# One block for spikes, routing, experts and results, with new round orders, GpSimd roots and longer register loads

## Chip, cores and metric

The kernel runs on one core of one Trainium2 chip. The metric is the device time of one execution in microseconds, as the median of several runs.

## What is computed

The input x has 8 batches of 128 channels and 32 x 32 positions, so 1024 tokens of 128 numbers per batch. Three layers follow each other:

```python
# layer 0: softmax attention, 8 heads of 16, with a residual
x = softmax(q @ k.T / 4) @ v @ w_out + b_out + tokens
# layer 1a: spiking attention on normalized tokens
z = (t - mean) / sqrt(var + 1e-5)
s_q, s_k, s_v = z @ Wq.T >= .25, z @ Wk.T >= .25, z @ Wv.T >= .3
t = t + (causal(s_q @ s_k.T) > .1) @ s_v
# layer 1b: one of 8 experts for each token
z = (t - mean) / sqrt(var + 1e-5)
e = argmax(softmax(z @ Wr + br))
t = t + gelu(z @ W1[e] + b1[e]) @ W2[e] + b2[e]
```

The counts of layer 1a are whole numbers. Experts are 128 to 512 to 128.

## The kernel before

The program runs in four stages, each of which opens a block of its own: five instruction streams, one for each engine, which all meet at the block's end.

**Attention** (`attention_kernel`) fills the first two thirds. It leaves the tokens in SBUF as t_all, 64 tiles of 128 tokens by 128 channels, with each token's mean and variance in mv_a. The change doesn't touch it.

**Middle** (`middle_kernel`, L862 to L1389) makes the spikes, the masks, the counts and the routing. TensorE's results go to a ring of six PSUM banks. `round_jobs` writes out the order of the jobs of a round r by hand, and the list STAGE strings the rounds together. PLACE gives each job its place in the ring, TAKEN says who must have read a bank before it is filled anew. Each engine walks the same list and does its share. In round r stand:

- "mask" (10 jobs) and "diag" (2): scores of batch r, from spike rows. ScalarE turns mask banks to 0 or 1 with Sign (L1164), VectorE those on the diagonal (L1259).
- "spike" (4) and "spike_v" (2): projections of batch r + 1, which VectorE compares with the thresholds (L1242, L1250).
- "turn" (2): transposes of the normalized rows z of batch r + 2, copied by ScalarE (L1154). z is made by GpSimd for four tiles of a batch (L986) and by ScalarE for four (L1172).
- "count" (2): masks times value spikes of batch r, added to t_all by VectorE (L1268).
- "turn2" (2) and "logit": batch r - 1, normalized anew to z_all, transposed (L1052) and multiplied by Wr (L1111, L1113).
- "sum": running numbers of the experts' tokens of batch r - 1 (L1125, L1127).

The order of the scores is given by SCORES:

```python
SCORES = [("diag", 0)] + [("mask", i) for i in range(6)] + [("diag", 1)] + [("mask", i) for i in range(6, len(MASKS))]
```

Beside the ring VectorE makes the statistics of batch r - 1 ahead of the first diagonal (`statistics`, L1276 to L1284), ScalarE the square root (`root2`, L1184, which has its function table loaded each time), VectorE reciprocal and shift ahead of the second diagonal (`inverse2`, L1289, L1291), and ScalarE eight normalized tiles after the eighth mask (`z2_of`, L1178). The expert is chosen by VectorE in eight steps, each of which waits for the one before (`choose`, L1304 to L1313), between the two counts. `positions` (L1321 to L1325) gives each token a row in DRAM, and GpSimd scatters the rows of z_all, with the token's number in column 128, into rows_in by eight indirect DMAs a batch (`scatter`, L993). At the end `table` makes, for 71 slots of up to 128 tokens, the expert, the start of its weights and the row; SyncE fills the experts' last tiles up with empty rows (L960, L961).

**Experts** (`expert_kernel`, L1392 to L1541) go through the 71 slots. SyncE loads a slot's rows (L1439) at most eight ahead. TensorE transposes them (L1458), makes the hidden layer (L1466) from weights that VectorE copies out (`weights_of`, L1515, L1516), ScalarE applies Gelu (L1502), TensorE makes the output (L1475), VectorE adds b2 (L1526), and GpSimd scatters the 128 rows to rows_tok by the token's number (L1446). A slot's expert, weight start and row are read into registers, four slots at a time (GROUP = 4), by SyncE (L1429), TensorE (L1485) and VectorE (L1531, six registers, since results come two slots late).

**Results** (`result_kernel`, L1544 to L1603): when all scatters have landed, SyncE and ScalarE read rows_tok back in 16 DMAs of 256 KB (L1557), VectorE multiplies and adds to t_all (L1569), TensorE transposes (L1579), ScalarE copies (L1591), SyncE writes out (L1600).

Of the kernel before, what the change touches and what calls it, by code (L numbers as in the profile page):

```python
# [4 lines left out]
F32 = mybir.dt.float32  # L5
# [12 lines left out]
P = 128  # L18
KT = N // P
# [782 lines left out]
SCORES = [("diag", 0)] + [("mask", i) for i in range(6)] + [("diag", 1)] + [("mask", i) for i in range(6, len(MASKS))]  # L802
# [8 lines left out]
def round_jobs(r):  # L811
# [47 lines left out]
POOL_Z = 4  # L859


def middle_kernel(nc, sb, psum, sem, w_raw, s_raw, wr, br, t_all, z_all, mv, ident, rows_in, tails, p_max, gain, slot_expert,  # L862
# [10 lines left out]
    std2 = sb("std2", [P, TILES], F32)  # L873
# [18 lines left out]
    col = [sb(f"col{i}", [P, KT], F32) for i in range(4)]  # L892
# [32 lines left out]
    s_std2 = sem("m_std2")  # L925
    s_rstd2 = sem("m_rstd2")
    s_shift2 = sem("m_shift2")
    s_z2 = sem("m_z2")
# [7 lines left out]
    N_CONST = 11  # L936
# [12 lines left out]
    with nc.Block() as block:  # L949
        @block.sync  # L950
        def _(sp):
            sp.dma_start(w_r[:, :], wr).then_inc(s_w, 16)
            sp.dma_start(b_r[:, :, :], br.unsqueeze(0).unsqueeze(0).broadcast_to([1, KT, E])).then_inc(s_w, 16)
            load_weights(sp)
            sp.wait_ge(s_cut, 4)
            sp.dma_start(rows_in[E * REGION:E * REGION + (FILLERS - E) * P, :].rearrange("(i p) c -> p i c", p=P),
                         tails[:, E:FILLERS, :]).then_inc(s_tail, 16)
            for e in range(E):
                sp.wait_ge(s_pos, B + 1)
                row = sp.value_load(tail_row[0:1, e:e + 1], min_val=0, max_val=E * REGION - P)  # L960
                sp.dma_start(rows_in[bass.ds(row, P), :], tails[:, e, :]).then_inc(s_tail, 16)  # L961

        @block.gpsimd
        def _(pool):
            def fill(ap, value):
                pool.memset(ap, value).then_inc(s_c, 1)
# [722 lines left out]
```

## Time and profile before

| | us |
|---|---|
| median of 3 runs | 1243.26 |
| lowest, highest | 1242.04, 1245.73 |
| the profiled execution | 1240.29 |
| its span | 1238.5 |

Busy in that span: TensorE 1094.5 us (88%), VectorE 877.3 (71%), ScalarE 806.8 (65%), GpSimd 307.6 (25%). Times in the rows are microseconds from the start of the span, unless marked ns. PE is TensorE, PEld its weight load, DVE VectorE, ACT ScalarE, POOL GpSimd, SP SyncE; a q behind the name is that engine's instruction queue or DMA queue. The bracket at the end of a timeline row is the time that the engine stood idle before it, with what ended the wait. "L1059" is a line of the kernel before. A busy share over the span mixes stages with different limits.

### The profile page before, as it was taken

What the parts mean: (1) busy time and instruction counts of PE and PEld (TensorE: products, weight loads), DVE (VectorE), ACT (ScalarE), POOL (GpSimd) and SP (SyncE); (2) the same over time, 40 slices, a digit from 0 to 9 for tenths busy, and PEclk for the clock granted to TensorE, in tenths of its full rate; (3) what the DMA queues carried; (4) which work ended last, traced back from release to release, by engine and by line L of the source; (5) the groups of instructions that cost most, each with busy time, mean ns of one, the idle gap of its engine ahead of it and who ended that gap; (6) DMA issues with size and microseconds to landing.
All of it is one profiled execution on the core that took longest, in us unless ns stands there. A gap on an engine that the chain in (4) does not pass through costs nothing. (4 is left out here: it accounts for less than half of the span.)

```text
span 1238.5 us, 23604 instructions
## 1 busy us (share of the span) xinstructions
PE 1094.5 (88%) x8048; PEld 537.0 (43%) x8048; DVE 877.3 (71%) x1988; ACT 806.8 (65%) x1732; POOL 307.6 (25%) x375
## 2 busy tenths in 40 slices
PE   5999999999999999999999999988877653898974
PEld 2123333333333333333333333335645443888873
DVE  4899879879879878988988988516565633444435
ACT  2177777777777777777877877865756541455542
POOL 4131041041041032022113100104354333444440
PEclk7699999999999999999999999998889855999996
DMA  5528028018108206405504600006000001222219
GB/s 128 106 70 158 1 60 150 27 34 171 25 2 179 48 1 143 85 2 105 123 2 92 120 2 2 18 1 169 19 26 27 24 28 54 62 62 61 62 46 272
DMA packets 73355, 85.52 MB, mean 69 GB/s; under 512 B 15656, under 2 KB 57256, under 8 KB 71704
## 3 DMA queue, kind: packets, MB, share of 16 engines
q1 hardware_dynamic: 64248, 72.65, 27.1%
q0 software_dynamic: 4320, 8.89, 2.0%
q10 hardware_dynamic: 4672, 2.49, 0.9%
q8 instruction: 68, 1.11, 0.4%
q14 instruction: 47, 0.39, 0.1%
HBM read 57.08 MB, written 26.65 MB: 68 GB/s over the span
## 5 line engine op out<-in xcount | busy, mean ns | idle before, releaser
L730 DVE TENSOR_REDUCE neg_half<-slot 128x1 f32<-128x512 f32 x1024 | 633.8, 682 | 101.5 <-PE slot L505 84.1
L644 ACT ACTIVATE probs<-ring 128x512 f32<-128x512 f32 x1024 | 528.7, 603 | 135.1 <-PE ring L514 132.6
L514 PE MATMUL ring<-stack_q,stack_k 50*128 50x512 bf16 (+1 forms) x2048 | 419.2, 382 | 2.0
L556 PE MATMUL acc<-probs,v_sb 128*32 128x512 f32 x2048 | 272.7, 605 | 0.1
L514 PEld LDWEIGHTS ring<-stack_q,stack_k 50*128 50x128 bf16 (+1 forms) x2048 | 151.9, 93 | 257.1 <-issue 109.3
L507 PE MATMUL slot<-twin_k,twin_q 48*128 48x512 bf16 x512 | 182.7, 391 | 20.4 <-DMA twin_q<-parts_dram 12.3
L505 PE MATMUL slot<-stack_k,stack_q 48*128 48x512 bf16 x512 | 162.1, 392 | 2.8 <-DVE neg_half L730 2.8
L1502 ACT ACTIVATE hid_t<-ps_h,b_of 128x128 f32<-128x128 f32 x284 | 80.9, 368 | 79.5 <-PE ps_h L1466 74.6
L424 POOL CAST m_parts<-neg_max 128x16 bf16<-128x16 f32 x32 | 6.3, 196 | 380.2 <-DVE neg_max L736 380.2
L1446 POOL DMA_INDIRECT rows_tok<-y,x_in x71 | 71.1, 1001 | 99.2 <-DVE y L1526 99.2
L1466 PE MATMUL ps_h<-xt,w_of 128*128 128x128 f32 x568 | 78.2, 282 | 17.6 <-DVE w_of L1516 16.6
L507 PEld LDWEIGHTS slot<-twin_k,twin_q 48*128 48x128 bf16 x512 | 47.5, 93 | 95.1 <-DVE neg_half L730 73.0
L993 POOL DMA_INDIRECT rows_in<-z_all,pos x64 | 62.7, 980 | 100.8 <-DVE pos L1325 76.5
L1466 PEld LDWEIGHTS ps_h<-xt,w_of 128*128 128x128 f32 x568 | 70.6, 196 | 21.0 <-DVE w_of L1516 19.4
L1475 PE MATMUL ps_y<-w_sb,hid_t 128*128 x568 | 75.8, 277 | 0.4 <-ACT hid_t L1502 0.4
L1475 PEld LDWEIGHTS ps_y<-w_sb,hid_t 128*128 128x128 f32 x568 | 69.8, 194 | 0.6 <-issue 0.6
L556 PEld LDWEIGHTS acc<-probs,v_sb 128*32 128x32 f32 x2048 | 40.3, 108 | 58.0 <-issue 52.0
L1164 ACT ACTIVATE mask<-bank 128x512 bf16<-128x512 f32 (+1 forms) x80 | 33.5, 465 | 45.4 <-PE bank L1075 43.3
L440 POOL CAST parts<-full 128x512 bf16<-128x512 f32 x28 | 17.1, 610 | 149.6 <-ACT full L687 149.6
L1526 DVE TENSOR_TENSOR y<-ps_y,b_sb 128x128 f32<-128x128 f32 x71 | 20.5, 289 | 40.1 <-PE ps_y L1475 38.6
L471 POOL TENSOR_SCALAR xr<-xr,b_sum 128x1024 f32<-128x1024 f32 x8 | 22.8, 2844 | 94.2 <-DMA xr<-in_x 94.2
L1515 DVE COPY b_of<-b_sb 128x4 f32 x71 | 11.9, 167 | 39.9 <-issue 22.2
(161 smaller groups left out, 1146.3 us busy)
## 6 DMA issues: line engine op xcount, KB each, us to landing
parts_dram<-parts SPq DMA_DIRECT2D x30, 384.0 KB, 5.7
stack_k<-parts_dram SPq DMA_DIRECT2D x16, 384.0 KB, 6.2
stack_q<-parts_dram SPq DMA_DIRECT2D x32, 192.0 KB, 7.5
x_in<-rows_in SPq DMA_DIRECT2D x71, 64.5 KB, 1.9
xp<-in_x SPq DMA_DIRECT2D x8, 512.0 KB, 4.6
stack_k<-parts_dram SPq DMA_DIRECT2D x16, 256.0 KB, 3.8
xr<-in_x SPq DMA_DIRECT2D x8, 512.0 KB, 4.5
out<-out_t SPq DMA_DIRECT2D x16, 256.0 KB, 2.1
```

Source lines behind the costliest of these rows:

```text
L505: return pe.matmul(out[:, :], stack_q[u % STACK_BUFS][rows, qhalf, h, cols], stack_k[u % STACK_BUFS][rows, h, HALF:N], start=True, stop=True)
L507: return pe.matmul(out[:, :], twin_q[u % TWIN_BUFS][:, qhalf, h, cols], twin_k[u % TWIN_BUFS][:, h, :], start=True, stop=True)
L514: return pe.matmul(out[:, :], stack_k[s % STACK_BUFS][rows, h, kt * P:(kt + 1) * P], stack_q[s % STACK_BUFS][rows, half, h, :], start=star ...
L556: mm = pe.matmul(acc[32 * h:32 * h + 32, :], v_sb[s // G % 2][:, kt, s % G * HG + h, :], probs[:, j % PROBS, h, :], start=(kt == 0), stop= ...
L644: act.activation(probs[:, j % PROBS, h, :], ring[n % S_BANKS][:, :], ACT.Exp).then_inc(s_empty[n % S_BANKS], 1)
L730: dve.tensor_reduce(neg_half[q % 2][:, half, k:k + 1], slot[n % M_BANKS][:, :], AX.X, ALU.max, negate=True).then_inc(m_empty[n % M_BANKS], 1)
L993: pool.indirect_dma_start(rows_in, bass.IndirectOffsetOnAxis(ap=pos[:, t:t + 1], axis=0), z_all[:, t, :], None).then_inc(s_sent, 16)
L1164: act.activation(mask[b % 2][:, m, lo:hi], bank_of(job)[:, 0:hi - lo], ACT.Sign).then_inc(s_taken["act"], 1)
L1446: pool.indirect_dma_start(rows_tok, bass.IndirectOffsetOnAxis(ap=x_in[:, s % X_RING, C:C + 1].bitcast(U32), axis=0), y[:, s % Y_RING, :], ...
L1466: mm = pe.matmul(ps_h[s % 2][:, k * P:(k + 1) * P], w1_of[:, s % 2, k * P:(k + 1) * P], xt[:, s % 2, :], start=True, stop=True)
L1475: mm = pe.matmul(ps_y[s % 2][:, 0:C], hid_t[:, s % 2, k * P:(k + 1) * P], w2_flat[:, bass.ds(start + k * C, C)], start=(k == 0), stop=(k = ...
L1502: last = act.activation(hid_t[:, s % 2, k * P:(k + 1) * P], ps_h[s % 2][:, k * P:(k + 1) * P], ACT.Gelu, bias=b1_of[:, s % 2, k:k + 1])
```

## The change

Middle, experts and results become functions that return their five streams (`middle_stage`, `expert_stage`, `result_stage`), and one block runs them one behind the other on each engine:

```diff
         with ExitStack() as ctx:
-            middle_kernel(nc, *allocators(ctx), w_raw, s_raw, ...)
-        with ExitStack() as ctx:
-            expert_kernel(nc, *allocators(ctx), ...)
-        with ExitStack() as ctx:
-            result_kernel(nc, *allocators(ctx), z_all, t_all, gain, ident, rows_tok, s_told, out)
+            middle, bank, zt, zt2, all_taken = middle_stage(...)
+            expert, all_up = expert_stage(...)
+            result = result_stage(...)
+            with nc.Block() as block:
+                @block.sync
+                def _(sp):
+                    middle[0](sp)
+                    expert[0](sp)
+                    result[0](sp)
...
```

The experts use the ring's six banks and the middle's zt2 for hid_t and y; the results use four banks and zt. Before its first transpose TensorE waits until all banks of the ring are read (`all_taken`), and before the results until all xt and Gelu are done (`all_up`). VectorE now waits for the table before it loads the slots' experts, as the block's end did before.

The order of a round:

```diff
-SCORES = [("diag", 0)] + [("mask", i) for i in range(6)] + [("diag", 1)] + [("mask", i) for i in range(6, len(MASKS))]
+SCORES = [("mask", i) for i in range(4)] + [("diag", 0)] + [("mask", i) for i in range(4, 7)] + [("diag", 1)]
+SCORES += [("mask", i) for i in range(7, len(MASKS))]
...
             if i % 2 and spikes:
                 jobs.append(spikes.pop(0))
+            if i == 5 and r >= 2:
+                jobs.append(("sum", r - 2, None))
+        jobs.append(("count", r, 0))
     jobs += spikes
-    if r >= 1:
-        jobs += [("turn2", r - 1, j) for j in range(2)]
     if r + 2 < B:
         jobs += [("turn", r + 2, j) for j in range(2)]
     if r >= 1:
+        jobs += [("turn2", r - 1, j) for j in range(2)]
+    if 0 <= r < B:
+        jobs.append(("count", r, 1))
+    if r == B:
+        jobs.append(("sum", r - 2, None))
+    if r >= 1:
         jobs.append(("logit", r - 1, None))
-    if 0 <= r < B:
-        jobs += [("count", r, j) for j in range(2)]
-    if r >= 1:
+    if r == B:
         jobs.append(("sum", r - 1, None))
```

VectorE's work in a round r moves with it: at the first mask it chooses the experts of batch r - 2, with one of the eight statistics of batch r - 1 issued behind each choosing step ahead of that step's wait, and then makes the variances:

```diff
+            def step(instruction, beside=lambda: None):
                 steps[0] += 1
                 instruction.then_inc(s_v, 1)
+                beside()
                 dve.wait_ge(s_v, steps[0])
...
+        def choose_and_spread(r):
+            if r >= 2:
+                choose(r - 2, lambda k: spread(r - 1, k))
+            else:
+                for k in range(KT):
+                    spread(r - 1, k)
+            variances(r - 1)
```

Ahead of the first diagonal it makes the shift and four of the batch's eight normalized tiles (`normal2`), ScalarE the other four behind the last mask. GpSimd makes the inverse root from the variance in one instruction, and its other work is reordered; from batch 3 on ScalarE makes all eight tiles of z, one behind each of the first eight masks of a round:

```diff
+        def inverse_root(b):
+            cols = slice(b * KT, (b + 1) * KT)
+            pool.wait_ge(s_var2, b + 1)
+            pool.tensor_tensor(rstd2[:, cols], var2[:, cols], power[:, :], ALU.pow).then_inc(s_rstd2, 1)
...
-            for b in range(3, B):
-                z_of(b)
...
-                if b >= 4:
-                    scatter(b - 4)
-            for b in range(B - 4, B):
-                scatter(b)
+        for r in range(1, B + 1):
+            inverse_root(r - 1)
+            if r >= 3:
+                scatter(r - 3, range(4, KT))
+            if r >= 2:
+                scatter(r - 2, range(4))
+        scatter(B - 2, range(4, KT))
+        scatter(B - 1, range(KT))
```

Register loads and rows:

```diff
-    GROUP = 4
+    GROUP = 24
...
-            count_up(z_all[:, :, C].bitcast(I32), [[P, TILES]], 0, 1)
+        count_up(z_all[:, :, C].bitcast(I32).rearrange("p (n q) -> p n q", q=4), [[HALF, 2 * B], [1, 4]], 0, 4)
...
-                          rows_tok[4 * n * P:(4 * n + 4) * P, :].rearrange("(t p) c -> p t c", p=P)).then_inc(s_back[n], 16)
+                      rows_tok[4 * n * P:(4 * n + 4) * P, :].rearrange("(p q) c -> p q c", q=4)).then_inc(s_back[n], 16)
```

With it a token's number is such that the four rows of rows_tok that one partition reads back lie side by side.

## Rows read from the trace of the kernel before

**Rows 1.** Windows, the full rounds: us, each engine's busy us, PEclk, DMA share, GB/s.

```profile
859.39:1003.68 144.29, 109.04 (x801) 80.09 (x799) 80.63 (x297) 89.22 (x195) 56.97 (x62) 0.88 0.07 23
```

**Rows 2.** Waits of PE in the rounds: waiter, releaser, us in total, times, longest.

```profile
PE bank L1075 <- DVE diag L1259: 13.6, 7, 3.3
PE bank L1052 <- ACT z_all L1178: 7.5, 8, 2.3
PE ps_sum L1125 <- DVE chosen L1313: 6.5, 5, 1.7
PE ps_logit L1111 <- ACT zt L1154: 3.9, 3, 2.2
PE bank L1052 <- issue: 2.6, 5, 0.9
```

**Rows 3.** Timeline of all engines, end of routing to the first expert slot.

```profile
1032.50 0.95 POOL L993 DMA_INDIRECT rows_in<-z_all,pos  x1 [0.30 <-issue]
...
1039.71 1.93 SPq L1439 DMA_DIRECT2D x_in<-rows_in  x4
...
1041.73 0.45 PE L1458 MATMUL ps_x<-ident,x_in 128*128 128x128 f32 x1 [20.35 <-DMA x_in<-rows_in]
```

**Rows 4.** Timeline, expert stage's scatters and the first read-back.

```profile
1049.85 1.03 POOL L1446 DMA_INDIRECT rows_tok<-y,x_in  x1 [16.39 <-DVE y L1526]
...
1103.01 1.05 POOL L1446 DMA_INDIRECT rows_tok<-y,x_in  x1 [0.84 <-DVE y L1526]
...
1202.77 0.96 POOL L1446 DMA_INDIRECT rows_tok<-y,x_in  x1 [0.62 <-DVE y L1526]
1209.95 2.67 SPq L1557 DMA_DIRECT2D z_all<-rows_tok  x4
```

**Rows 5.** Register loads by line: count, ns min/median/max, first and last start.

```profile
L960 SPq TENSOR_LOAD <-tail_row x8: 263/268/487, 1022.7 to 1030.7; - x8
...
L1429 SPq TENSOR_LOAD <-slot_row x18: 219/302/805, 1039.0 to 1183.1; - x18
...
L1531 DVEq TENSOR_LOAD <-slot_expert x18: 597/1420/1535, 1039.0 to 1192.2; - x18
...
L1532 DVEq FUSED_REGOPS  x18: 139/157/198, 1039.7 to 1193.4; - x18
```

**Rows 6.** DMA issues: queue, count, us to landing.

```profile
rows_tok<-y,x_in POOLq DMA_INDIRECT x71, 2.2
```

**Rows 7.** Windows, weight loads and read-back, columns as in rows 1.

```profile
841.00:846.00 5.00, 5.00 (x12) 2.33 (x11) 1.76 (x3) 1.10 (x3) 4.45 (x13) 0.70 1.04 340
846.00:850.00 4.00, 4.00 (x33) 3.35 (x32) 3.02 (x5) 1.30 (x3) 1.23 (x2) 1.00 1.06 290
...
1214.50:1220.50 6.00, 4.07 (x16) 2.83 (x16) 6.00 (x23) 0.57 (x2) 0.00 (x0) 0.59 1.19 294
```

**Rows 8.** Timeline of DVE, last routing: start, us, line, operation.

```profile
1005.48 1.64 DVE L1276 BATCH_NORM_STATS2 stats<-t_all 128x6 f32<-128x128 f32 x8
1007.15 0.64 DVE L1280 BATCH_NORM_AGGREGATE mv<-stats 128x2 f32<-128x6 f32 x8
...
1018.01 0.23 DVE L1297 TENSOR_REDUCE col<-ps_logit 128x8 f32<-128x64 f32 x1 [9.33 <-PE ps_logit L1113]
...
1018.82 0.22 DVE L1304 TENSOR_REDUCE col<-prob 128x8 f32<-128x64 f32 x1 [0.32 <-ACT prob L1188]
...
1020.59 0.22 DVE L1313 TENSOR_TENSOR chosen<-work,col 128x64 bf16<-128x64 f32 x1
```

**Rows 9.** Timeline of DVE, first normalization and a round's spike reads.

```profile
838.04 1.17 DVE L1354 TENSOR_SCALAR z<-t_all,mv_a,rstd 128x128 f32<-128x128 f32 x4
...
946.28 1.28 DVE L1242 TENSOR_SCALAR spikes<-bank 128x512 bf16<-128x512 f32 x2
```

**Rows 10.** Windows, a round's first jobs, columns as in rows 1.

```profile
941.96:944.65 2.69, 2.69 (x18) 1.17 (x13) 2.55 (x14) 1.58 (x3) 1.07 (x1) 1.00 0.00 0
```

**Rows 11.** Lines: busy us, mean ns, idle before; GpSimd's scaling.

```profile
L986 POOL TENSOR_SCALAR z<-t_all,mv_a,rstd 128x128 f32<-128x128 f32 x21 | 16.4, 788 | 7.0 <-PE bank L1044 6.8
```

More of the change, by code:

```diff
@@ L891, in middle_kernel @@
     place = sb("place", [P, KT, E], F32)
-    col = [sb(f"col{i}", [P, KT], F32) for i in range(4)]
+    above = sb("above", [P, KT, E], F32)
+    own = sb("own", [P, KT, E], F32)
+    col = [sb(f"col{i}", [P, KT], F32) for i in range(5)]
     run = [sb(f"run{i}", [P, E], F32) for i in range(2)]
@@ new lines, in vector @@
+        dve.wait_ge(s_cut, 2)
+        for job in STAGE:
+            kind, b, args = job
+            if kind == "spike":
+                spiked(job)
+            elif kind == "spike_v":
+                spiked_v(job)
+            elif kind == "mask" and args == 0 and b:
+                if b == 2:
+                    dve.wait_ge(s_c, N_CONST)
+                choose_and_spread(b)
+            elif kind == "diag":
+                if args == 0 and b:
+                    normal2(b - 1)
+                on_diagonal(job)
+            elif kind == "turn2" and b == B - 1 and args == 0:
+                choose_and_spread(B)
+                normal2(b)
+            elif kind == "logit":
+                less_max(b)
+                if b == B - 1:
+                    choose(b)
+            elif kind == "count":
+                counted(job)
+            elif kind == "sum":
+                positions(b)
@@ new lines, in vector, with all_taken, expert_stage @@
+        table()
+        step(dve.reciprocal(std1[:, :], p_max[:, :]))
+        dve.tensor_tensor(gain[:, :], p_max[:, :], std1[:, :], ALU.mult)
+    def all_taken(eng):
+        for name in ("act", "dve"):
+            eng.wait_ge(s_taken[name], max(TAKEN[job] for job in IN_RING if taker(job) == name))
+    return (sync, gpsimd, tensor, scalar, vector), bank, zt, zt2, all_taken
+def expert_stage(nc, sb, sem, bank, zt2, all_taken, weights, s_ew, s_sent, s_tail, s_table, s_told, ident, slot_expert, slot_start,
@@ L1544, in result_kernel, with sync @@
-def result_kernel(nc, sb, psum, sem, z_all, t_all, gain, ident, rows_tok, s_told, out):
+    def sync(sp):
+        regs = [sp.alloc_register(f"row{k}") for k in range(GROUP)]
+        sp.wait_ge(s_table, 2)
+        for s0, n in groups():
+            sp.load(regs[0:n], slot_row[0:1, s0:s0 + n])
+            row = [sp.snap(regs[j], min_val=0, max_val=E * REGION + (FILLERS - E - 1) * P) for j in range(n)]
+            if s0 == 0:
+                sp.wait_ge(s_sent, 16 * TILES)
+                sp.wait_ge(s_tail, 16 * (E + 1))
+            for j in range(n):
+                s = s0 + j
+                if s >= X_RING:
+                    sp.wait_ge(s_turn, s - X_RING + 1)
+                    wait_told(sp, s - X_RING)
+                sp.dma_start(x_in[:, s % X_RING, :], rows_in[bass.ds(row[j], P), :]).then_inc(s_x[s % X_RING], 16)
@@ new lines, in vector, with tensor @@
+    def vector(dve):
+        for t in range(TILES):
+            dve.wait_ge(s_back[t // 4], 16)
+            dve.scalar_tensor_tensor(out=t_all[:, t, :], in0=z_all[:, t, 0:C], scalar=gain[:, t:t + 1],
+                                     in1=t_all[:, t, :], op0=ALU.mult, op1=ALU.add).then_inc(s_add, 1)
+    def tensor(pe):
+        all_up(pe)
+        for n in range(2 * B):
+            pe.wait_ge(s_add, 4 * (n + 1))
+            if n >= RINGS:
+                pe.wait_ge(s_oc, n - RINGS + 1)
+            for q in range(4):
+                mm = pe.transpose(ps[n % RINGS][:, q * P:(q + 1) * P], t_all[:, 4 * n + q, :], ident[:, :])
+            mm.then_inc(s_ot, 1)
```

1039 lines of the change are left out of this document (497 added, 542 removed).

## The prediction

> **What bounds the kernel now.** I read the page first (busy shares, the 40 slices), then the stages in windows, then what TensorE waits for, then the routing and the two stage ends instruction by instruction. The attention stage, up to about 834 us, is not touched. Behind it lie four stretches.
>
> The seven full spike and routing rounds take 144.29 us; TensorE is busy for 109.04 of them, VectorE 80.6, ScalarE 89.2, GpSimd 57.0 [rows 1]. No engine is full: they wait for each other in a ring of six banks. The reader is to see in [rows 2] that TensorE stands for 13.6 + 7.5 + 6.5 + 3.9 + 2.6 = 34.1 us, for VectorE's spike and diagonal reads (which stand behind the statistics), for ScalarE's normalized rows, and for the chosen experts.
>
> The routing of the last batch follows, to the experts' first transpose at 1041.73. The last scatter is issued by 1033.45, but the first row load leaves at 1039.71: 6.3 us in which nothing moves, the end of a block [rows 3].
>
> The experts run from 1041.73 to the last scatter at 1202.77. One slot follows another at 1.89 us (0.84 idle and 1.05 of issue), yet the 70 steps from 1049.85 to 1202.77 average 2.185 [rows 4]. The surplus is 152.9 - 70 x 1.895 = 20.3 us. It belongs to the register loads: VectorE's takes 1.42 us, once every four slots [rows 5].
>
> The results begin 7.2 us behind the last scatter's issue [rows 4], although such a scatter lands 2.2 us after issue [rows 6], and then run at the pace of the transfers, 294 GB/s with the DMA engines full [rows 7].
>
> **The change, part by part.**
>
> *Rounds.* TensorE's jobs are the same; what changes is where it stands. Walked for a round with all parts, zero at the end of the last logits: VectorE subtracts the maximum and gets the exponentials at 0.8 (1018.01 to 1018.82 [rows 8]), plus 0.1 for the signal. Then come eight choosing steps with the eight statistics between them. A step alone holds 0.25 us (seven from 1018.82 to 1020.59), mostly waiting for its own result; a statistic takes 1.64 / 8 = 0.2 [rows 8] and fills that wait, so I take 0.3 for a pair, 2.5 for eight. Aggregation and variance take 0.95, which gives 4.4. Two spike reads at 0.64 each [rows 9] end at 5.1 and 5.7. Normalization: shift 0.25, four tiles on VectorE 1.17 [rows 9], at 7.2; diagonal at 7.8, third spike 8.5, positions, five short steps, 1.1, at 9.6, fourth spike 10.2, diagonal 10.9. TensorE has 2.9 us of jobs for the banks that are free (the old round's first seven, one mask fewer, fill 941.96 to 944.65 [rows 10]), so it stands 2.2 us before the third spike projection, then 0.5 at the diagonal, 0.3 and 0.7 before the two value projections: 3.7 in all. The old waits for the normalized rows and the chosen experts are gone, since both now have counting or projections in front of them. Five rounds at 3.7, the first (nothing to choose) at 1.3 and the seventh (no projections left to cover the block) at 6.0 make 25.8, against 34.1: a gain of 8.3. Bounds: nothing, if new waits take the old ones' place; 20, if VectorE keeps up and TensorE's clock, granted at 0.88 in the mean [rows 1], stays up. I take the walk, as both its sides come from rows.
>
> *ScalarE and the inverse roots.* ScalarE loses the square root and with it the table load that each root brings. It gives four second normalizations a round to VectorE and takes four first ones from GpSimd from batch 3 on, so it still makes twelve tiles. At 89 busy us in 144 it has room; hidden, counted at nothing. If its room goes, the second transpose of z_all is late. GpSimd gains a power of 128 x 8 elements. No row shows one. Below: 0.1 us, as GpSimd's scaling of 128 columns takes 0.79 [rows 11], so eight columns at that pace are almost free. Above: as long as 3 us, were an element's power sixty times as dear as its scaling. I take 0.7, near that row. In a round VectorE has two spike reads (1.3 us) before it needs the root, so 0.7 is hidden; beyond 1.2 us the surplus is paid in each of eight passes.
>
> *Last routing.* From the end of the logits of batch 6: variances at 4.4, root at 5.1. Now GpSimd has twenty scatters left instead of sixteen (the second half of batch 5, batches 6 and 7) and they are queued behind that root. At 0.95 + 0.30 each [rows 3] they take 25.2, plus 0.5 for the few slow ones: 30.8. Their positions (about 9.8 and 17.9 us by the same walk) and SyncE's eight tail stores are ready earlier. The last lands 1.3 us later (2.2 from issue [rows 6]), the first row load takes 1.9 and 0.1 to issue: the first transpose at 34.2. Before it stood at 1041.73 - 1003.68 = 38.05. Gain 3.8; the block's end gives more, but the scatters moved later take 5.1 of it back.
>
> *Register loads.* 24 slots a load leave three groups instead of eighteen: 17 inner loads become 2. The old one costs 20.3 / 17 = 1.19 a time. A new one on VectorE holds 26 registers instead of 6. SyncE's load takes 0.268 for one register and 0.302 for four: 0.011 for each further one; the register operations behind it take 0.157 for six, 0.026 each [rows 5]. That adds 0.22 + 0.52: 1.93 a time, 3.9 for two. Gain 16.4. The other bound is VectorE's own 1.42 / 6 = 0.24 for each register: 6.4 a time, 12.9 in all, gain 7.4. I take the first, since only it comes from the same instruction with two lengths.
>
> The notes bear on this. The Trainium skill, Runtime: NRT & Kernel Launch, section Instruction fetch mechanics, says that such a load costs about 200 ns for every register even in bulk (it speaks of loads from HBM). By that rule, an estimate from its figure, two loads would be longer by 2 x 20 x 0.2 = 8 us and the sum 7.6 us worse; SyncE's rows disagree with it.
>
> *Second block end.* Results can start 2.2 + 0.2 behind the last issue instead of 7.2: gain 4.8. TensorE, ScalarE and VectorE have waits of their own for what they touch, and these are over by then.
>
> *Rows by fours.* The read-back of 4.2 MB now has 2 KB runs in DRAM, but in SBUF the pieces stay 512 B with a gap. Loads of the experts' weights ran at 340 GB/s over 2 KB runs and at 290 where the DRAM pieces were 512 B [rows 7]; the read-back has 294. So 4.2 / 294 against 4.2 / 340 gives 1.9 us at most, nothing at least; no reason for a loss, as packets don't get smaller. I take 1.0, half, since one side is like each row.
>
> *Sum.* 8.3 + 3.8 + 16.4 + 4.8 + 1.0 = 34.3. The profiled execution took 1240.29 us (span 1238.5), so 1206.0; the median of the three runs, 1243.26, lies 3.0 above it, and the median after is forecast at 1209.
>
> **The rivals.**
>
> *The root is slow (ends slower).* GpSimd makes the power, VectorE waits for it at the shift with the diagonal, two spikes and so TensorE's ring behind it, and the scatters queue behind it too. It decides from where 8 x (p - 1.2) exceeds 34.3 + 3.7: p = 6.0 us. At 8 us it gives 1240.3 + 3.0 - 34.3 + 54.4 = 1263. For it: no row shows a power. Against: its element would be 120 times a scaled one of GpSimd (6.0 / 8 against 0.79 / 128). 4%.
>
> *Loads dear per register.* VectorE's load is five times SyncE's, and nothing in the trace says whether that is length or drain. Time: 1209 + 9.0 = 1218. Against: its shortest, of four registers on an idle engine, took 0.6. 13%.
>
> *The rounds gain nothing.* The choosing block is put ahead of everything, TensorE runs dry in one long wait instead of several short ones, and its clock, at its lower level of 1.2 GHz in parts of these rounds, falls more often. 1209 + 8.3 = 1217. 17%.
>
> *The rounds gain double.* The pairs overlap fully and the clock stays at 2.4 GHz: 1209 - 11.7 = 1197. 14%.
>
> *By fours does nothing.* The transfer keeps its 512 B packets: 1210; inside the forecast.
>
> **How the numbers follow.** The forecast itself, 1203 to 1214, has 52%. The range takes in both 1217 cases and the 1197 one: 1194 to 1220, leaving out the slow root, both dear cases together and a few us at either end. A time within 0.3% (3.7 us) is about what measuring can't tell from no change. All cases but the slow root are faster by over 0.3%: 0.94; same 0.02, slower 0.04.
>
> **What would show it.** Right: eighteen VectorE loads become three, and scatters in the expert stage step at 1.89 us but for two steps under 4; no stretch over 2.5 us between the last scatter and the next stage's first load; rounds of about 19.4 us; one square-root table load; twenty GpSimd scatters without a gap at the end of routing. Wrong: VectorE waiting for rstd2 from GpSimd over 1 us, a VectorE load over 4 us, TensorE waiting over 4 us a round for spikes, or the expert stage not under 150 us.

## The result and the profile after

The median of 20 runs is 1240.69 us (1236.52 to 1246.45) against 1244.74 for the kernel before on the same chips: a ratio of 0.9963 [0.9949, 0.9977], about 4.6 us of gain where 34.3 were forecast. The profiled execution took 1238.39 us, its span is 1236.6 (before: 1240.29 and 1238.5). The page after, busy time by engine and the slices of TensorE and of its clock:

```profile
PE 1105.2 (89%) x8040; PEld 546.1 (44%) x8048; DVE 882.6 (71%) x2012; ACT 783.8 (63%) x1698; POOL 308.9 (25%) x364
...
PE   5999999999999999999999999997887752989894
...
PEclk7599999999999999999999999998978755989996
```

ScalarE lost the table loads as intended (806.8 to 783.8 us busy), and TensorE is busy for longer with the same work: its clock is lower behind the attention.

Where the profiled execution moved, stage by stage (start of the first logits, of the last logits, of the experts' first transpose, of their last scatter, of the read-back, end):

| stretch | before | after | difference | forecast |
|---|---|---|---|---|
| to the first logits | 872.36 | 875.60 | +3.2 | with the next |
| first to last logits | 141.4 | 143.7 | +2.3 | with the next |
| last logits to first transpose | 27.9 | 27.9 | 0.0 | -12.1 in all three |
| experts | 161.0 | 157.3 | -3.8 | -16.4 |
| to the read-back | 7.2 | 2.4 | -4.8 | -4.8 |
| results | 28.5 | 29.7 | +1.2 | -1.0 |
| span | 1238.5 | 1236.6 | -1.9 | -34.3 |

Of the first row 1.5 us arose ahead of the middle, where both programs are alike. The sign of the whole came out by luck in part: 8.6 us won in the experts and at the second block end stand against 6.7 lost in the other rows, where 13.1 were to be won. The windows after: the stretch of [rows 1], then the rounds behind the logits of batches 1, 2 and 3:

```profile
859.39:1003.68 144.29, 115.10 (x796) 82.44 (x801) 80.75 (x310) 67.97 (x163) 51.70 (x48) 0.82 0.06 19
893.04:915.38 22.34, 17.08 (x122) 11.50 (x122) 12.97 (x48) 10.91 (x27) 9.43 (x9) 0.88 0.08 27
915.38:939.58 24.20, 19.49 (x121) 13.75 (x122) 12.25 (x47) 11.03 (x27) 9.43 (x9) 0.78 0.08 24
939.58:963.77 24.19, 19.33 (x120) 13.73 (x122) 12.28 (x48) 8.04 (x19) 9.42 (x9) 0.78 0.07 23
```

The round ahead of these took 17.44 us (875.60 to 893.04), under the 19.4 of the walk. It has four scatters; the slow ones have eight in an unbroken row. The reader should compare the length of a round, not the busy times: VectorE has 12 to 13 us of work in 24.

The waits after, in 860 to 1030 (waiter, releaser, us in total, times, longest):

```profile
ACT zt L1175 <- remote: 23.6, 4, 5.9
...
DVE t_all L1284 <- remote: 18.5, 5, 7.2
...
DVE spikes_v L1266 <- PE bank L1074: 11.7, 4, 3.6
...
PE bank L1123 <- issue: 9.2, 16, 1.4
```

None of the waits of [rows 2] is the leader any more. "Remote" means that no instruction of this core ended near the time of the release: what was waited for had been done before. The kernel before has no wait of that name in this stretch. The timelines of GpSimd, VectorE, ScalarE and TensorE in the third round show what it is:

```profile
901.66 1.04 POOL L1007 DMA_INDIRECT rows_in<-z_all,pos  x1 [0.20 <-issue]
...
910.59 0.96 POOL L1007 DMA_INDIRECT rows_in<-z_all,pos  x1 [0.30 <-issue]
...
906.04 0.68 DVE L1266 TENSOR_SCALAR spikes_v<-bank 128x512 bf16<-128x512 f32 x1
910.35 0.69 DVE L1266 TENSOR_SCALAR spikes_v<-bank 128x512 bf16<-128x512 f32 x1 [3.63 <-PE bank L1074]
913.16 0.69 DVE L1284 TENSOR_TENSOR t_all<-t_all,bank 128x512 f32<-128x512 f32 x1 [2.12 <-remote]
...
913.22 2.07 ACT L1175 ACTIVATE zt<-bank 128x512 f32<-128x512 f32 x4 [5.90 <-remote]
...
905.58 1.16 PE L1089 MATMUL bank<-w_t,zt 128*128 128x128 f32 x8 [0.32 <-issue]
...
907.08 0.22 PE L1123 MATMUL bank<-spikes_v,diag 128*128 128x128 bf16 x1
907.14 1.04 PE L1066 MATMUL bank<-ident,z 128*128 128x128 f32 x8
908.02 1.04 PE L1074 MATMUL bank<-ident,z_all 128*128 128x128 f32 x8
```

TensorE finishes the second value projection at 906.74, the first count (L1123) at 907.30, the transposes of z (L1066) between 907.74 and 908.18 and those of z_all (L1074) by 909.06, by its own records. VectorE reads the second value projection at 910.35 and the count at 913.16, ScalarE the first transpose of z at 913.22, 1.67 us after GpSimd's last scatter of the row ends (910.59 + 0.96 = 911.55). The semaphore records of the trace say the same: the five signals that TensorE sent from 907.30 to 909.05 are recorded from 913.14 to 913.37, 0.06 us apart, up to 5.8 us late. VectorE's own signal of 911.04 is recorded at 911.05, and TensorE goes on with the counts at 911.19, so VectorE's signals were not held with TensorE's. VectorE and ScalarE stand for most of the time from 907 to 913 and wait for work that is done; afterwards the logits run at the lower clock (3.58 us for what takes 1.95 in the round before; granted clock 0.56 from 914 to 925).

The experts' stage, its loads (nanoseconds min/median/max, first and last start):

```profile
L1561 DVEq TENSOR_LOAD <-slot_expert x3: 2077/5605/5914, 1037.8 to 1148.8; - x3
```

```profile
L1516 PEldq TENSOR_LOAD <-slot_start x3: 1742/1802/2142, 1048.2 to 1156.9; - x3
```

and GpSimd's scatters around the second group's load:

```profile
1094.74 0.96 POOL L1477 DMA_INDIRECT rows_tok<-zt,x_in  x1 [0.84 <-DVE zt L1555]
1102.29 0.96 POOL L1477 DMA_INDIRECT rows_tok<-zt,x_in  x1 [6.59 <-DVE zt L1555]
1106.60 1.03 POOL L1477 DMA_INDIRECT rows_tok<-zt,x_in  x1 [3.34 <-DVE zt L1555]
1109.54 1.03 POOL L1477 DMA_INDIRECT rows_tok<-zt,x_in  x1 [1.91 <-DVE zt L1555]
```

Three steps take 14.8 us instead of 5.7 at the pace of 1.9: 9.1 us at this place, where 1.93 were forecast. A VectorE load of 26 registers takes 5.6 us, 0.216 each, against 1.42 for six in [rows 5]. TensorE's load of 24, 1.8 us, comes on top. Over the whole stage the 70 steps take 149.6 us, a surplus of 17.0 over 70 x 1.895, where it was 20.3 before and 3.9 were forecast.

The two block ends and the power of 128x8, which had no row before:

```profile
1204.55 0.96 POOL L1477 DMA_INDIRECT rows_tok<-zt,x_in  x1 [0.62 <-DVE zt L1555]
...
1206.93 5.59 SPq L1596 DMA_DIRECT2D z_all<-rows_tok  x6
```

```profile
L1014 POOL TENSOR_TENSOR rstd<-var,power x8: 1642/1671/1677, 865.5 to 1013.7; 128x8 f32<-128x8 f32 x8
```

### The profile page after: what moved, and what is told of

It is laid out like the page before. It is cut to its first block and busy times, and to the rows that moved or that the text cites. A ratio compares the mean times of both kernels' runs of the same rounds, so it can differ in the third digit from the quotient of the medians.

```text
span 1236.6 us, 23492 instructions
## 1 busy us (share of the span) xinstructions
PE 1105.2 (89%) x8040; PEld 546.1 (44%) x8048; DVE 882.6 (71%) x2012; ACT 783.8 (63%) x1698; POOL 308.9 (25%) x364
## 5 line engine op out<-in xcount | busy, mean ns | idle before, releaser
L1532 ACT ACTIVATE zt<-bank,b_of 128x128 f32<-128x128 f32 x284 | 81.2, 368 | 95.3 <-PE bank L1496 92.2
L1477 POOL DMA_INDIRECT rows_tok<-zt,x_in x71 | 73.8, 1040 | 88.4 <-DVE zt L1555 86.0
L1496 PE MATMUL bank<-xt,w_of 128*128 128x128 f32 x568 | 80.0, 287 | 12.9 <-DVE w_of L1545 11.6
L1496 PEld LDWEIGHTS bank<-xt,w_of 128*128 128x128 f32 x568 | 73.2, 202 | 14.3 <-DVE w_of L1545 12.2
L1505 PE MATMUL bank<-w_sb,zt 128*128 x568 | 76.8, 279 | 0.4 <-ACT zt L1532 0.4
L1505 PEld LDWEIGHTS bank<-w_sb,zt 128*128 128x128 f32 x568 | 71.0, 196 | 0.6 <-issue 0.6
L1007 POOL DMA_INDIRECT rows_in<-z_all,pos x64 | 63.0, 985 | 24.2 <-issue 19.5
L1555 DVE TENSOR_TENSOR zt<-bank,b_sb 128x128 f32<-128x128 f32 x71 | 20.7, 291 | 52.6 <-issue 30.6
L1081 PE MATMUL bank<-zt,w_t 128*128 128x512 f32 x64 | 38.9, 703 | 5.2 <-DVE spikes L1258 3.9
```

Of the source, the lines that this page charges most:

```text
L1007: pool.indirect_dma_start(rows_in, bass.IndirectOffsetOnAxis(ap=pos[:, t:t + 1], axis=0), z_all[:, t, :], None).then_inc(s_sent, 16)
L1081: pe.matmul(out[:, :], w_t[:, s, :], zt[b % 2][:, half * HALF:(half + 1) * HALF], start=True, stop=True).then_inc(s_fill, 1)
L1477: pool.indirect_dma_start(rows_tok, bass.IndirectOffsetOnAxis(ap=x_in[:, s % X_RING, C:C + 1].bitcast(U32), axis=0), y[:, s % Y_RING, :], ...
L1496: mm = pe.matmul(ps_h[s % 2][:, k * P:(k + 1) * P], w1_of[:, s % 2, k * P:(k + 1) * P], xt[:, s % 2, :], start=True, stop=True)
L1505: mm = pe.matmul(ps_y[s % 2][:, 0:C], hid_t[:, s % 2, k * P:(k + 1) * P], w2_flat[:, bass.ds(start + k * C, C)], start=(k == 0), stop=(k = ...
L1532: last = act.activation(hid_t[:, s % 2, k * P:(k + 1) * P], ps_h[s % 2][:, k * P:(k + 1) * P], ACT.Gelu, bias=b1_of[:, s % 2, k:k + 1])
```

## The experiments

**Is it the row of scatters?** Theory: TensorE's signals come late beside an unbroken row of eight scatters. Rivals: the new order itself, the place in the instruction stream, or the root. Three kernels, each the changed one with one edit. The first splits the row:

```diff
         for r in range(1, B + 1):
             inverse_root(r - 1)
             if r >= 3:
                 scatter(r - 3, range(4, KT))
             if r >= 2:
+                if r < B:
+                    wait_filled(pool, ("count", r, 1))
                 scatter(r - 2, range(4))
```

> Edit: in each round GpSimd waits for the second count of the round before it issues the first four scatters of the newer batch, so that no eight scatters stand in a row and TensorE's counting part has none beside it. Theory (after the fifth scatter of a row, what TensorE signals is seen late, until the row ends): rounds 3 to 6 fall from 22.3 to 24.2 us to about 18, like round 2 with its four scatters (17.4), ScalarE's 5.9 us wait for the transposes in each of them goes, and the time falls by 15 to 25 us. Rival (the stall hangs on the place in the instruction stream, such as code loading): the waits stay in place, time within 3 us of the changed kernel.

1216.28 us, a ratio of 0.9774 [0.9740, 0.9809] to the kernel before: one wait more, and 24 us less than the changed kernel. No wait ends on "remote", and two of its rounds read:

```profile
893.96:911.36 17.40, 16.08 (x123) 11.08 (x121) 12.19 (x47) 10.91 (x27) 9.73 (x9) 0.90 0.10 32
928.75:946.15 17.40, 16.08 (x123) 11.23 (x122) 12.18 (x47) 8.03 (x19) 9.41 (x9) 0.90 0.10 31
```

Every round that had a row of eight now takes 17.4 us or less, what only the one with four scatters took. From first to last logits it takes 115.4 us, 26.0 less than in the kernel before. The second kernel takes all scatters out of the rounds:

```diff
-            if r >= 3:
-                scatter(r - 3, range(4, KT))
-            if r >= 2:
-                scatter(r - 2, range(4))
-        scatter(B - 2, range(4, KT))
-        scatter(B - 1, range(KT))
+        for b in range(B):
+            scatter(b, range(KT))
```

> Edit: all 64 scatters are issued behind the last root, none within the rounds. Theory of the scatter row: every round with all parts takes 17 to 18 us, TensorE's clock there is 1.0 but for one short stretch, no wait of ScalarE for a transpose over 1 us; the 44 scatters that now stand behind the rounds cost 44 x 1.27 = 56 us, so the whole is about 30 us slower than the changed kernel. Rival (code loading, or the order of the jobs itself): rounds 3 to 6 stay at 22 us and more, the whole is 56 us slower.

1265.89 us in one execution, 25 more than the changed kernel (about 30 were expected): rounds of 17.4 us too, but the 64 scatters then stand in a row at the end, and the first transpose waits for them. Scatters in rows of four cost the rounds nothing. One thing here does not fit the theory. The row of 64 runs from 988.07 to 1070.17, and TensorE's signals are not held beside it until its end. The last logits, done 8.2 us into the row, are read at once, and the last sums (L1145, done at 999.66) only 1.3 us late:

```profile
992.68 3.58 PE L1131 MATMUL ps_logit<-w_r,zt 128*128 128x8 f32 x16
...
996.30 0.23 DVE L1314 TENSOR_REDUCE col<-ps_logit 128x8 f32<-128x64 f32 x1 [3.22 <-PE ps_logit L1131]
...
1000.92 0.23 DVE L1348 TENSOR_TENSOR above<-ps_sum,run 128x64 f32<-128x64 f32 x1 [1.81 <-PE ps_sum L1145]
```

The root put back on ScalarE, with the reciprocal on VectorE:

```diff
-            pool.tensor_tensor(rstd2[:, cols], var2[:, cols], power[:, :], ALU.pow).then_inc(s_rstd2, 1)
+            act.activation(std2[:, cols], var2[:, cols], ACT.Sqrt).then_inc(s_std2, 1)
...
+            dve.wait_ge(s_std2, b + 1)
+            dve.reciprocal(rstd2[:, cols], std2[:, cols]).then_inc(s_rstd2, 1)
```

> Edit: the inverse root is made as before, square root on ScalarE behind the fourth mask and reciprocal on VectorE; GpSimd's power is gone. The power took 1.67 us and VectorE waited for it 7.0 us in eight passes, 1.8 of them in the last routing. If the power only costs its own wait: the square root with its table load of 1.28 us has the same time to hide in, so the time changes by less than 4 us either way, and the waits of rounds 3 to 6 stay. Rival (the power at the head of GpSimd's row is what makes the later signals late): rounds 3 to 6 fall to 18 us and the time by 15 us or more.

1243.64 us, 0.9973 [0.9949, 0.9996], and five of its rounds still take 18.6 to 27.9 us. VectorE still waits 28.8 us on "remote" for counts, in four waits. The power is not the cause of the hold-up, and its removal from the kernel that has the hold-up brings nothing.

**Length of the row, or its place?** The wait of the first experiment shortens the row and also moves half of it away from the counting. Three kernels tell these apart. A pause of three idle scalings of GpSimd between the two fours, both left where they were:

```diff
+                if 3 <= r < B:
+                    pause(r - 3)
                 scatter(r - 2, range(4))
```

> The changed kernel with one edit: between the fours of each row of eight scatters (rounds 3 to 7) GpSimd does three idle scalings of a 128x128 tile (0.79 us each, 2.4 us and more in all) and nothing waits for them; both fours stay beside the masks and the counting, where they were. Theory (the length of an unbroken row decides, since the four-scatter row of round 2 held nothing up): the held-up signals come through in the pause, no wait on 'remote' of more than 1.5 us is left, the rounds take 17.4 to 19 us instead of 22 to 24, and the time is 1215 to 1225 us. Rival (the place decides: whatever scatters lie beside the many small products of the counting hold its signals up): the row only ends 2.4 us later, rounds 22 to 26 us, time 1238 to 1255 us.

1218.41 us, 0.9791 [0.9759, 0.9823], one round of 17.4 us and four of 18.1 to 19.3. Most of the loss is gone with both fours beside the counting, but not all: the fours stand only 2.1 us apart (906.94 to 909.00), and TensorE's signals still come up to 1.9 us late. It was expected that no wait on "remote" over 1.5 us would be left; VectorE still has such waits of 3.3 us for a count and up to 2.3 for logits:

```profile
DVE col L1328 <- remote: 6.2, 3, 2.3
...
DVE t_all L1294 <- remote: 3.3, 1, 3.3
```

The row of eight whole, but moved behind the counting:

```diff
+            if 3 <= r < B:
+                wait_filled(pool, ("count", r, 1))
             if r >= 3:
                 scatter(r - 3, range(4, KT))
             if r >= 2:
                 scatter(r - 2, range(4))
```

> The changed kernel with one wait more: in rounds 3 to 7 GpSimd starts its unbroken row of eight scatters only when the last counting of the round is done, so that the row lies beside the turns, the logits and the next round's spikes and scores instead of beside the counting. The pause of e5 shortened the row and also opened a gap just where the counting runs, so length and place are not told apart yet. Theory L (length alone): TensorE's signals are late by some 4 us in each round behind the fifth scatter, wherever the row lies; waits on 'remote' or late releases return, rounds of 21 us or more, time over 1235 us. Theory P (length and the counting's run of small products together; the kernel before has rows of eight in rounds without a hold-up, and its counting does not lie beside them): no late signals; only the next inverse root, queued behind the row, is 2 to 4 us late, rounds 17.4 to 20.5 us, time 1215 to 1232 us.

1232.74 us, 0.9901 [0.9863, 0.9939], and rounds of 19.2 to 22.9 from the fourth on: between the two forecasts in time, and the hold-up is back, in another place. GpSimd's last scatter of a row, and ScalarE's next read of a mask bank that TensorE had filled by 944.6:

```profile
944.82 0.96 POOL L1007 DMA_INDIRECT rows_in<-z_all,pos  x1 [0.30 <-issue]
...
947.47 0.77 ACT L1187 ACTIVATE mask<-bank 128x128 bf16<-128x128 f32 x2 [6.11 <-remote]
```

So the place beside the counting is not needed. A signal sent at 944.09, 8.2 us into this row, still came at once; those of 944.30 and later were held. Part of this kernel's loss is the root queued behind the row: VectorE waits 18.1 us for it in five rounds. Last, a row of six:

```diff
             if r >= 2:
-                scatter(r - 2, range(4))
+                scatter(r - 2, range(2))
+                if r < B:
+                    wait_filled(pool, ("count", r, 1))
+                scatter(r - 2, range(2, 4))
```

> The changed kernel with rows of six scatters beside the counting in place of eight: two of the eight wait until the counting is done. Theory (TensorE's signals are held from about the fifth scatter of a row on until 1.6 us after its end): the row ends at some 909 instead of 911.5 after a start at 901.7, so the signals of the counting are late by up to 2.5 us less; the rounds take 18.5 to 21 us, time 1222 to 1234 us. Rival (six is still under the limit, whatever sets it): rounds of 17.4 us and 1215 to 1219 us. Rival (the hold-up does not go by the row's end): rounds of 22 us or more, over 1236 us.

1221.19 us, 0.9830 [0.9809, 0.9851], 0.8 under the theory's range of time; four of the five rounds with a row of six lie inside its 18.5 to 21 us (18.6 to 19.7), one takes 17.9. Last scatter of the row, and the late reader:

```profile
907.48 0.96 POOL L1007 DMA_INDIRECT rows_in<-z_all,pos  x1 [0.30 <-issue]
...
909.75 0.69 DVE L1269 TENSOR_SCALAR spikes_v<-bank 128x512 bf16<-128x512 f32 x1 [3.61 <-PE bank L1077]
```

The release follows the row's end again, by 1.3 us, though the row now ends 3 us earlier than with eight. For rows of six to eight in the rounds the hold-up goes by the row's end; the longer rows behind the last roots do not follow this, as the kernel with all scatters at the end shows.

**Did the kernel before have it?** It scatters eight in a row in each round. The same pause in the middle of its rows:

```diff
                 for t in range(b * KT, (b + 1) * KT):
+                    if t == b * KT + 4 and b < B - 2:
+                        pause(b)
                     pool.indirect_dma_start(rows_in, ...)
```

> The kernel before with the same three idle scalings in the middle of each of its rows of eight scatters for the first six sequences, which lie in the same part of the round as in the changed kernel, and yet no wait there ends on 'remote'. Theory A (the kernel before suffers too, only hidden under VectorE's own late steps, and what its profile shows as waits of the round is partly this): its rounds fall from 21.2 us towards 17.4 to 19, time 1220 to 1235 us. Theory B (its rounds are set by the order of the work alone, as my walk took it): the rounds stay within 0.5 us of 21.2, time 1240 to 1250 us. The first gives the new order little of the credit for the 17.4 us rounds, the second all of it.

1241.12 us, 0.9975 [0.9962, 0.9989]; first to last logits 141.0 us instead of 141.4, one round at 19.5 and the others as before. Theory B holds: its rounds are set by their order. The 3 us by which the median is lower do not lie in the rounds and stay unexplained. But the hold-up was there to be seen. GpSimd's last scatter and VectorE, in the trace of the kernel before:

```profile
972.48 0.96 POOL L993 DMA_INDIRECT rows_in<-z_all,pos  x1 [0.31 <-issue]
...
975.05 1.29 DVE L1250 TENSOR_SCALAR spikes_v<-bank 128x512 bf16<-128x512 f32 x2 [4.53 <-PE bank L1052]
```

VectorE is released 1.6 us after the row's end there too (973.44), 4.5 us after it began to wait. With the pause in the row VectorE's longest wait for a value projection falls from 4.5 to 1.1 us, and the rounds are no shorter for it: in that order the hold-up cost next to nothing. Why is read from the timeline and not tested: ScalarE has its eight normalized tiles to make until 973.77, and the rest of the round waits for them.

**The register loads.** Four slots a load again, in the changed kernel (GROUP = 4):

> Edit: four slots a register load again in the changed kernel. The stage of the experts took 161.0 us from first transpose to last scatter before and 157.3 with 24 slots, whose two inner loads cost 9.1 and about 9.5 us over the pace. Theory (VectorE's load costs some 0.2 us a register): 17 loads at 1.19 cost 20.3 instead of 18.6, so the stage takes 159 to 161 us and the time is 1 to 4 us longer than the changed kernel. Rival (the two long stops come from another thing than the load's length): the stage falls to 155 or less or rises over 165.

1245.93 us, 1.0016 [1.0000, 1.0031], 5.2 us above the changed kernel where 1 to 4 were expected; the stage takes 160.7 us instead of 157.3. Seventeen inner VectorE loads of median 1.45 us cost little more than two of 5.6 to 5.9 (a surplus of 20.7 us over the steps' pace against 17.0): the price goes mostly by the register, so grouping cannot remove it. It can only be put where VectorE has time: it is busy for 1.17 of the 1.9 us of a slot. One register a slot, behind its last work, in the kernel with the gap:

```diff
-            dve.load(regs[0:back + n], slot_expert[0:1, s0 - back:s0 + n])
+            dve.load(regs[s % 3:s % 3 + 1], slot_expert[0:1, s:s + 1])
```

> The kernel with the gap (1216.3 us), and VectorE loads one register a step, after its last work of the step, in place of 24 to 26 at once; TensorE and SyncE keep their three loads of 24. VectorE is busy for 1.17 of the 1.895 us of a step. Theory (VectorE pays about 0.22 us a register wherever the load stands; one load fits the 0.7 us that it has free in a step): the steps stay near 1.9 us except at TensorE's and SyncE's loads, the stage falls from about 158 us to 141 to 148 us, time 1199 to 1207 us. Rival (VectorE's free time of a step is no free time for the chain, it is waiting its turn there; a load of one costs 0.25 to 0.6 us in each of 71 steps): the steps are 2.1 to 2.5 us and the time 1216 to 1245 us.

1203.77 us, 0.9660 [0.9634, 0.9686]; the stage falls from 157.9 to 148.4 us, and the surplus over the steps' pace from 18.2 to 7.4: 5.4 us for each of VectorE's two inner loads. What is left are TensorE's and SyncE's three long loads. Singles there too, one slot ahead:

```diff
-            pe.load(regs[0:n], slot_start[0:1, s0:s0 + n])
+            pe.load(regs[s % 2:s % 2 + 1], slot_start[0:1, s:s + 1])
```

> The kernel with the gap and VectorE's single loads (1203.8 us), and TensorE also loads its register one a step, a step ahead, in place of 24 at once. Theory (a load of one takes TensorE's sequencer about 0.27 us while products of over 1 us are queued ahead of it, so it is hidden; the three loads of 24 take 1.5 us each and stood open): steps stay at 1.9 us, the two breaks of 1.5 to 2.8 us go, 1198 to 1202 us. Rival (TensorE's queue does not run ahead past a register load): each step 0.1 to 0.3 us longer, 1207 to 1222 us.

1196.44 us, 0.9606 [0.9578, 0.9634], the fastest kernel of this study, some 44 us under the changed one and 48 under the one before. The surplus falls to 4.2 us, so each of TensorE's two inner loads cost 1.6. Its VectorE loads, and the stage as a window:

```profile
L1565 DVEq TENSOR_LOAD <-slot_expert x71: 300/395/547, 1010.9 to 1159.2; - x71
```

```profile
1020.11:1165.08 144.97, 141.41 (x1207) 139.43 (x1207) 74.86 (x282) 81.20 (x284) 67.39 (x70) 0.98 0.24 65
```

71 loads of 0.395 us are 28 us of VectorE's time, more than before, and all of it hidden: TensorE is busy for 141.4 of 145.0 us. The same two edits in the kernel before, with nothing of the change:

> The kernel before with the single register loads alone (VectorE and TensorE one register a step; SyncE keeps its loads of four), nothing of the change in it. Theory (the loads of the expert stage are worth some 16 us when hidden, as the prediction had it for the stage, but hiding needs one a step and not fewer and larger ones; the kernel with the gap gained 20 us in all from it): the stage of 161.0 us falls to 145 to 148, time 1227 to 1231 us. Rival (part of those 20 us came from elsewhere, such as SyncE's loads of 24, so that here the loads of four on SyncE still stand open): stage 150 us or more, time 1232 us or more.

1226.82 us, 0.9879 [0.9853, 0.9904], and the stage 143.1 us instead of 161.0. So what the change meant to save there was real, 18 us in the stage of the profiled execution and 15 in the median, and is had without the change.

**Rows by fours** undone, in the kernel with the gap:

> The kernel with the gap (1216.3 us), with the rows by fours undone (token numbers and the read-back as in the kernel before: a 512 B run for each row). Theory (the 2 KB runs in DRAM bring nothing here, since the packets stay at 512 B of SBUF row): within 0.1% of the kernel with the gap, 1215.5 to 1217.5 us. What the prediction took: 1.0 us longer. Rival (by fours is even a loss, the result stage of the changed kernel being 1.1 us longer than before): 1.1 us shorter, 1215.2 us, and the result stage back at 28.6 us.

1211.80 us against 1216.28, but not for that reason. From the last expert scatter to the end it takes 32.0 us, with fours 31.7: nothing, as the theory said. The packets of the read-back are as small with fours as without: 3544 for 1.76 MB in the six microseconds of [rows 7], 3565 for 1.77 MB in the changed kernel from 1214.5 to 1220.5. Of the 7.8 us between the two profiled executions 5.3 lie between the last logits and the first transpose, at SyncE's eight copies of the rest tiles at the end of routing. In the kernel with the gap and in this one they read:

```profile
1004.26 16.73 SPq L974 DMA_DIRECT2D rows_in<-tails  x8
```

```profile
1004.32 8.12 SPq L974 DMA_DIRECT2D rows_in<-tails  x8
```

In the first the experts' rows are loaded at 1023.37, 10.2 us after the last scatter is issued, in the second at 1016.38, 3.2 after. Both kinds occur in profiled executions of kernels with one and the same code there, which is good for some 5 us in a profiled execution and may blur each comparison of medians here; how often each kind comes in the others is not known. One thing goes with the kind in all profiled executions of the changed order. Where the last sums are seen within 2.1 us and GpSimd's last row is unbroken (16, 20 or 64 scatters: the kernels with the gap, with all scatters at the end, with four slots a load, with the root on ScalarE, and with VectorE's single loads), the copies are 2.8 to 7.0 us apart while the row runs and 0.4 to 1.1 behind it. Where the last sums are held up by 3.7 to 4.5 us and the row breaks after twelve, the copies fall beside the last eight scatters and take the short time. Whether the unbroken row stretches them was not tried. One load for the eight registers instead of one ahead of each copy, in the fastest kernel:

```diff
...
+        sp.wait_ge(s_pos, B + 1)
+        sp.load(tail_regs, tail_row[0:1, 0:E])
         for e in range(E):
-            sp.wait_ge(s_pos, B + 1)
-            row = sp.value_load(tail_row[0:1, e:e + 1], min_val=0, max_val=E * REGION - P)
+            row = sp.snap(tail_regs[e], min_val=0, max_val=E * REGION - P)
```

> The same as the kernel with single loads on VectorE and TensorE, and SyncE loads the eight registers of the rest tiles at once in place of one ahead of each of its eight copies. In some profiled executions these eight copies take 8.1 us, in others 16.5 us, and there the first load of expert rows comes 9 us after the last scatter instead of 3. Theory (the register loads between the copies are what stretches them): always about 8 us or less, no executions of the longer kind, the median 3 to 5 us under that of the kernel without this edit. Rival (the copies themselves stretch, beside GpSimd's row of scatters): both kinds remain, the median within 1 us.

1197.91 us (1195.39 to 1202.02) against 1196.44 (1195.23 to 1198.02). The copies took 4.05 us in the profiled execution, yet the row load still left 3 us after the last scatter; no gain. Its row broke after twelve scatters, as that of the kernel without the edit did, so this run says nothing on the long kind: what brings it about stays open.

## Why the prediction was wrong

**Rounds: the step that failed is the walk.** It put TensorE's jobs against VectorE's times and took each signal as seen 0.1 us after it was sent. In the round with four scatters this was right, even cautious: 17.4 us against 19.4, so the new order is worth more than the 8.3 us of the walk: 26.0 in the kernel with the gap. With eight scatters in a row the signals of the value projection, the counts and the transposes arrive up to 5.8 us late (the first count, done at 907.30 and seen at 913.16), and rows cut in fours take this away. First to last logits became 2.3 us longer. The page of the kernel before showed no such cost, since its order hid it; the row was there (VectorE's 4.53 us for a filled bank) and was not read. I counted the scatters as GpSimd's time only, and the change moves two kinds of work, counting and transposes, beside them.

**Last routing: failed in the same way, and by a late start.** The walk had 34.2 us from the end of batch 6's logits to the first transpose, it took 39.4 (1007.85 to 1047.28). VectorE waits up to 7.2 us for a count beside a row of eight, on "remote". The twenty scatters then took 1015.52 to 1043.31, 27.8 us instead of 25.7, with one break of 2.2 us for late positions. They began 7.7 us behind the logits instead of 5.1. The load left 2.97 us after the last issue instead of 7.2, since the block's end is gone, but over the 2.5 that the prediction named. Even the fastest kernel takes 37.7 us here: its last sums, done at 1000.61, are seen at 1004.34, and its row breaks for 2.1 us as well.

**Register loads: a mis-sized term.** Forecast 1.93 us for a load of 24, measured 9.1 at the first inner one. I took SyncE's 0.011 us a register for VectorE's; VectorE's own row gave 0.24, and 0.216 was measured. TensorE's load, which I put at nothing, brought 1.6 us each time. The trace thus agrees, for VectorE while the experts run, with the figure that the prediction quoted from the Trainium skill, Runtime: NRT & Kernel Launch, section Instruction fetch mechanics; for SyncE and TensorE, and for VectorE's first load ahead of the experts, it does not, as 24 registers took 1.4 to 2.1 us there, 0.06 to 0.09 each. My argument for the low value (same instruction, two lengths) compared lengths on the wrong engine. And even the dear rival (12.9 us for two loads) was too mild: the surplus over the steps' pace was 17.0.

**The power: mis-sized, harmless.** 1.67 us instead of 0.7, beyond the 1.2 that a round hides; VectorE waited 7.0 us for it in eight passes, 1.8 at most, mostly where the hold-up already set the round. The kernel with the root on ScalarE is no faster, hold-up and all; without the hold-up the swap was not tried.

**Second block end: right**, 4.8 us. **Rows by fours:** nothing, the rival inside the forecast. The 290 GB/s that I took for pieces of 512 B in [rows 7] were moved in packets of 2 KB (567 for 1.16 MB), so that row was no case of small packets. That the stage is 1.2 us longer is not explained by them, since undoing them did not give it back; in three profiled executions with the old code there it took 28.5, 28.8 and 29.4 us, so most of it may be no difference at all.

**The chances.** Of the rivals, "the rounds gain nothing" (17%) and "loads dear per register" (13%) both came, and both more strongly than priced. The range left out the two together; 1209 + 8.3 + 9.0 = 1226 would have been its honest upper end, and even that lacks the hold-up. The sign was right, the chance of it (0.94) too high for a sum in which the two largest terms rested on one assumption each.

## What to carry to other kernels

Before jobs are moved on one engine, read who is told late beside the other engines' rows in the old trace: a wait for a bank that is long filled costs nothing in one order and the whole gain in the next. Break rows of indirect DMAs on GpSimd after about four while other engines wait for TensorE, and leave a gap: with 3 to 4 us between the fours the rounds took 17.4 us, with 2.1 us of idle work they took up to 19.3. Where a cost goes by the item, larger groups don't lower it: issue one item a step, in the time that the engine has free.

## What was not expected of the hardware

- Beside a row of six or eight indirect DMAs issued 1.26 us apart, signals of TensorE that are sent late in the row reach VectorE and ScalarE only later, the last of them 1.3 to 1.7 us after the row's end: 913.22 for 911.55, 947.47 for 945.78, 909.75 for 908.44, and 975.05 for 973.44 in the kernel before. The first signal held was sent 5.1 us into the row in one round (906.74), and one sent 8.2 us into another still came at once (944.09). Rows of four 3 us and more apart show nothing of it; 2.1 us apart, signals came up to 1.9 us late. Beside rows of 20 and 64 the signals of the last logits came at once and those of the last sums 1.3 us late, long before the row's end. VectorE's own signals came within 0.01 us beside a row of eight. What holds TensorE's was not found.
- TensorE's granted clock is low behind such waits: 0.56 from 914 to 925 in the third round and 0.78 in the rounds of 24 us. In rounds of 17.4 us it was 0.90 or 1.00, and they took the same time at both.
- A VectorE register load from SBUF takes 0.216 us a register in a load of 26 while the experts run, but 2.08 us for 24 before they start, and 0.39 us for a single one. TensorE's and SyncE's loads of 24 take 1.4 to 2.1 us at any time.
- GpSimd's power of 128x8 takes 1.67 us, twice a scaling of 128x128 (0.79, [rows 11]).
- SyncE's eight copies of 64 KB at the end of routing take about 8.1 or about 16.5 us in the same code.
